# Stage 2 of a session-projection and state-space kernel: a predicated copy into the input tile, six input tiles, natural time order, loops written out

## The chip, the cores and the metric

The kernel runs on one core of one Trainium2 chip, as one launch. The metric is the device time of a launch in microseconds (us). "PE" is TensorE, "PEld" its weight loads, "DVE" VectorE, "ACT" ScalarE, "POOL" GpSimd, "SP" SyncE, which here issues every DMA.

## The reference

Two residual layers over x of shape (32 batches, 128 channels, 2048 times), f32:

```python
def _L0_cond_ref(x, session_ids, channel_counts, seq_lens, W_sess, b_sess, W2, b2):
    xm = x * cmask[:, :, None]
    h = jnp.einsum('bct,bch->bht', xm, W_sess[session_ids]) + b[:, :, None]
    h = jax.nn.gelu(h, approximate=False)
    out = jnp.einsum('bht,hs->bst', h, W2) + b2[None, :, None]
    return out * tmask[:, None, :]
...
def _L1_cond_ref(u, log_dt, C, log_A_real, A_imag, D, length):
    K = _get_kernel(log_dt, C, log_A_real, A_imag, Lq)      # 2048 taps per channel from 64 complex modes
    y = jnp.fft.irfft(uf * kf[None], n=n)[..., :Lq]         # causal convolution of u with K
    y = y + u * D[:, None]
    return y * mask[:, None, :]
x = x + _L0_cond_ref(...)
x = x + _L1_cond_ref(...)
```

## The kernel before, in words

**Setup** computes tables from the state-space parameters: powers of the modes (`l_re`, `l_im`, `z1`, `z2`), per-channel step coefficients (`turn_t`) and the first 256 taps of each channel's kernel (`taps`). The taps are written to a DRAM scratch, from which a Toeplitz block per channel is later loaded (`toep`).

**Stage 1** is the first layer, in 128 blocks of 512 times (`blocks_pe`, `gelus`, `blocks`, `blocks_pool`), and its loops are written out. PE makes the hidden units and the projection, ACT the GELU and the bf16 high half `g_hi`, DVE the low half `g_lo` and the time mask, POOL the mask itself and the residual sum (`add_x`, L445). That sum is written time-reversed within each 128 times and stored to `mid_scratch`.

**Stage 2** is the second layer, in 64 pairs of channels (GH = 2 channels, g = 0, 1). A tile of a pair holds on its 128 partitions 4 stretches of time by 32 batches, and in it 2 channels by 512 times. For pair j, in order:

- SP loads the input into `xt[j % 4]` (four slots that share the memory of `x_in`) and the Toeplitz blocks into `toep[j % 4]` (`load_group`, L362 and L365).
- POOL makes the mode powers `e32` (`powers`, L244, L246, L249: three operations) two pairs ahead, and `steps` (`step_matrices`, L256) one pair ahead.
- PE transposes the input (`turn`, L986) and the powers (`input_matrices`, L997); ACT and DVE split both into bf16 halves (L565, L852, L857); PE forms the inputs of the states (`state_inputs`), carries the states over four steps (`carry`, L1028) with DVE copying each result (`keep_states`, L847), applies the Toeplitz blocks (`local`: L973, L974, L975 with `toep` as the moving operand, twelve passes of 256 and twelve of 128 columns a pair), and adds what comes from the states (`from_state`, L1055, with `e32` as the moving operand).
- DVE multiplies the finished PSUM bank by the 0/1 mask of valid times into `y_m` (`mask_output`, L863). POOL adds the input, read time-reversed, into `o_sb` (`add_input`, L478). SP waits for that sum, stores it in four DMAs (L377), and only then loads the input of pair j + 4 into the slot that is free (L362).

No planner sets the order: each engine executes its program in order, and the orders are written out by hand in `pairs_pe`, `pairs_dve`, `pairs_pool`, `halves` and `store_pairs`. They are software-pipelined: in iteration j, PE transposes the input of pair j + 1 right after the first carry of pair j, and runs `from_state` of pair j - 1 in the middle and at the end. DVE masks the two channels of pair j - 1 in iteration j. Through `peeled`, the first and the last four pairs stand by themselves, and the 14 groups of four between them run in a hardware loop on each engine:

```python
def peeled(eng, count, body):
    body(0, True, False)
    with eng.Fori(1, count - 1) as i:
        body(i, False, False)
    body(count - 1, False, True)
```

## Time and profile before

| what | value |
|---|---|
| time, median of 3 runs (range) | 1061.97 us (1058.77 to 1062.93) |
| the profiled execution: its own time | 1058.46 us |
| its span, first to last instruction | 1056.7 us |
| PE, POOL, DVE, ACT busy, share of the span | 89%, 83%, 61%, 42% |
| granted TensorE clock, mean of the span | 0.973 of full speed |

Setup takes up to about 106 us, stage 1 up to about 509 us, a turn-over up to about 536 us, and stage 2 the rest. A share of the whole span is an average over these; what bounds a stage is to be read in the stage. Times of rows are in us from the start of the span.

### The profile page before, as it was taken

The numbers are of one execution on the slowest core, as the hardware profiler recorded it, in microseconds if no ns is written. First come the engines' busy times: TensorE is split into PE (matmuls) and PEld (weight loads), VectorE is DVE, ScalarE is ACT, GpSimd is POOL, SyncE is SP. The second block draws the span as 40 slices with busy tenths as digits, with TensorE's granted clock in tenths as the row PEclk, the third lists the DMA queues.
The fourth block names the chain that finished last, engine by engine and source line by source line (L and its number), as shares of the span: only waits on it lengthen the run. The fifth ranks groups of instructions, "written<-read, shape, count | busy, mean of one in ns | idle before, by whom it ended". The sixth has DMA issues, their size and how long they took to land.

```text
span 1056.7 us, 19714 instructions
## 1 busy us (share of the span) xinstructions
PE 937.6 (89%) x6192; PEld 668.7 (63%) x6218; DVE 644.9 (61%) x1087; ACT 441.9 (42%) x657; POOL 873.5 (83%) x701
## 2 busy tenths in 40 slices
PE   0020999999999999999799999999999999999997
PEld 0020644444444444444489899899998899899886
DVE  7999266666666666666355555555565555555554
ACT  2000488888888888888122222222222222222220
POOL 3901289999999999999879898999999899899984
PEclk9985799999999999999899999999999999999999
DMA  3000056666656666667736656665666556665664
GB/s 101 0 0 0 9 172 181 195 177 188 192 178 193 182 183 195 176 193 139 199 79 165 156 154 161 164 163 153 157 162 171 153 150 165 156 172 153 158 161 110
DMA packets 109987, 156.23 MB, mean 148 GB/s; under 512 B 15346, under 2 KB 52602, under 8 KB 109946
## 3 DMA queue, kind: packets, MB, share of 16 engines
q1 hardware_dynamic: 109946, 155.73, 54.0%
q8 instruction: 20, 0.33, 0.1%
q14 instruction: 21, 0.17, 0.1%
HBM read 88.39 MB, written 67.30 MB: 147 GB/s over the span
## 4 chain that ended last, share of the span: by engine, by line
PE 35%; POOL 30%; issue 13%; DVE 12%; ACT 5%; DMA 2%; POOLq 2%; SPq 1%; DVEq 0%; ACTq 0%
PE hid_ps L944 17%; POOL g L478 7%; POOL etmp L244 7%; POOL etmp L246 7%; POOL steps L256 5%; PE bank L953 4%; PE bank L954 4%; PE bank L952 3%; DVE g_lo L824 3%; POOL e L249 3%; ACT g_hi L553 2%; ACT hid_ps L549 2%; DVE hv L608 2%; DMA x_in<-mid_scratch 1%; PE hid_ps L1028 1%
## 5 line engine op out<-in xcount | busy, mean ns | idle before, releaser
L944 PE MATMUL hid_ps<-x_in,w_mask 128*128 128x512 f32 x512 | 244.7, 601 | 40.8 <-ACT w_mask L531 39.8
L824 DVE TENSOR_TENSOR g_lo<-hid_ps,g_hi 128x1024 bf16<-128x1024 f32 x128 | 156.7, 1224 | 158.5 <-ACT g_hi L553 155.2
L456 POOL TENSOR_SCALAR tmask<-time_row,batch_col 128x512 f32<-128x512 f32 x128 | 200.6, 1568 | 20.5 <-ACT batch_col L524 20.5
L565 ACT ACTIVATE u_hi<-hid_ps 128x512 bf16<-128x512 f32 x128 | 76.4, 597 | 334.1 <-PE hid_ps L986 334.1
L478 POOL TENSOR_TENSOR g<-mid_m,x_in 128x512 f32<-128x512 f32 x128 | 162.3, 1268 | 55.0 <-DVE mid_m L863 54.8
L549 ACT ACTIVATE hid_ps<-hid_ps,batch_col 128x512 f32<-128x512 f32 x256 | 169.2, 662 | 75.8 <-PE hid_ps L944 74.5
L445 POOL TENSOR_TENSOR mid_out<-mid_m,x_in 128x512 f32<-128x512 f32 x128 | 162.2, 1268 | 45.1 <-DVE mid_m L816 45.0
L944 PEld LDWEIGHTS hid_ps<-x_in,w_mask 128*128 128x128 f32 x512 | 98.5, 193 | 123.2 <-issue 105.3
L1028 PE MATMUL hid_ps<-s,steps 128*128 128x32 f32 (+1 forms) x1024 | 159.7, 279 | 1.5 <-DVE s L847 1.4
L1028 PEld LDWEIGHTS hid_ps<-s,steps 128*128 128x128 f32 x1024 | 134.0, 191 | 19.7 <-DVE s L847 14.5
L847 DVE TENSOR_SCALAR s<-hid_ps,flip 128x64 f32<-128x64 f32 (+1 forms) x320 | 106.1, 332 | 64.4 <-PE hid_ps L975 48.8
L852 DVE TENSOR_TENSOR u_lo<-hid_ps,u_hi 128x512 bf16<-128x512 f32 x128 | 88.5, 692 | 75.3 <-ACT u_hi L565 68.2
L553 ACT ACTIVATE g_hi<-hid_ps 128x1024 bf16<-128x1024 f32 x128 | 131.1, 1024 | 4.0
L1055 PE MATMUL bank<-e,s 128*128 128x256 f32 x512 | 132.6, 382 | 0.0
L973 PE MATMUL bank<-mid_out,u_hi 128*128 128x256 bf16 (+1 forms) x512 | 125.9, 246 | 0.0
L974 PE MATMUL bank<-mid_out,u_hi 128*128 128x256 bf16 (+1 forms) x512 | 125.8, 246 | 0.0
L975 PE MATMUL bank<-mid_out,u_lo 128*128 128x256 bf16 (+1 forms) x512 | 112.6, 246 | 0.0
L863 DVE TENSOR_TENSOR mid_m<-bank,omask 128x512 f32<-128x512 f32 x128 | 87.8, 686 | 33.1 <-PE bank L1055 29.7
L953 PE MATMUL bank<-g_hi,w2lo 128*128 128x512 bf16 x256 | 97.0, 379 | 1.4
L954 PE MATMUL bank<-g_lo,w2hi 128*128 128x512 bf16 x256 | 97.0, 379 | 0.0
L816 DVE SCALAR_TENSOR_TENSOR mid_m<-bank,b_col,tmask 128x512 f32<-128x512 f32 x128 | 94.9, 742 | 1.0 <-PE bank L954 1.0
L1055 PEld LDWEIGHTS bank<-e,s 128*128 128x128 f32 x512 | 87.4, 190 | 6.6
(155 smaller groups left out, 1427.9 us busy)
## 6 DMA issues: line engine op xcount, KB each, us to landing
x_in<-in_x_dram SPq DMA_DIRECT2D x128, 256.0 KB, 3.5
mid_scratch<-mid_out SPq DMA_DIRECT2D x64, 512.0 KB, 4.4
x_in<-mid_scratch SPq DMA_DIRECT2D x64, 512.0 KB, 4.4
out_dram<-g SPq DMA_DIRECT2D x256, 128.0 KB, 2.0
mid_out<-kernel_scratch SPq DMA_DIRECT2D x64, 256.0 KB, 4.7
w_raw<-in_L_cond_W_sess_dram SPq DMA_DIRECT2D x32, 128.0 KB, 3.5
w_raw<-in_L_cond_W_dram SPq DMA_DIRECT2D x1, 128.0 KB
kernel_scratch<-taps_half SPq DMA_DIRECT2D x8, 16.0 KB, 7.9
```

Of the source, the lines that this page charges most:

```text
L445: pool.tensor_tensor(mid_out[s][:, cols].rearrange("p (c t) -> p c t", t=T)[:, :, T - 1::-1], mid_m[u % 2][:, :].rearrange("p (c t) -> p c ...
L456: pool.tensor_scalar(tmask[u % 4][:, :], time_row[:, cols], batch_col[u // NBLK][:, 1:2], None, ALU.is_lt).then_inc(mask_ready, 1)
L478: pool.tensor_tensor(o_sb[s % 2][:, g, :, :].rearrange("p a (c t) -> p a c t", t=T), y_m[u % 2].rearrange("p a (c t) -> p a c t", t=T), xt ...
L549: act.activation(hid[:, h, :], hid[:, h, :], ACT.Gelu, bias=batch_col[u // NBLK][:, 2 + h:3 + h]).then_inc(gelu_done, 1)
L553: act.activation(g_hi[u % 4][:, :, :], hid[:, :, :], ACT.Copy).then_inc(g_high, 1)
L824: dve.tensor_tensor(g_lo[u % 4][:, :, :], hid_ps[u % 2][:, :, :], g_hi[u % 4][:, :, :], ALU.subtract).then_inc(g_low, 1)
L944: pe.matmul(o, w_mask[s][:, cols], x_in[s][:, q * BLK:(q + 1) * BLK], start=True, stop=True).then_inc(hid_ready, 1)
L953: pe.matmul(o, w2lo[:, h, :], g_hi[u % 4][:, h, :], start=False, stop=False)
L954: ins = pe.matmul(o, w2hi[:, h, :], g_lo[u % 4][:, h, :], start=False, stop=h == 1)
L973: pe.matmul(out_, left_hi, right_hi, start=start, stop=False, skip_group_check=skip)
L1028: ins = pe.matmul(v_ps[q % 2][:, g, dst * B:(dst + n) * B], step, s32[q % 4][:, g, src * B:(src + n) * B], start=False, stop=True, skip_gr ...
L1055: ins = pe.matmul(y_ps[q % 2 * 2 + g][:, a * SUP:(a + 1) * SUP], s32[q % 4][:, g, a * P:(a + 1) * P], rows, start=False, stop=True, skip_g ...
```

## The change

- The multiply by the mask (DVE) and the residual sum (POOL) become one `copy_predicated` on DVE: where the mask is set, y is copied from PSUM **over the input** in the tile `xt`. (The input's own contribution is in the taps already: to the tap at lag 0, the skip weight D and now also 1 are added, through `lag0` and `d_rows`.) `y_m` and `o_sb` are gone, and SP stores from `xt`.
- `xt` has six tiles in place of four; the two more use `mid_out[1]`. The input of pair j + 5 is loaded after pair j has been selected and the store of pair j - 1 has landed; the Toeplitz block of pair j + 4 after the stores of pair j are issued.
- Input and output keep natural time order. What was reversed in the data is now reversed in other operands: `e32` is written backwards by POOL, and PE reads `toep` and `e32` as moving operands with step -1. Setup writes `x1` and the halves of the taps backwards, and `state_inputs` swaps the halves of `b_hi` and `b_lo`.
- Stage 2 has no hardware loops; all 64 pairs are written out on every engine.
- Setup: the four DMAs of D leave the head of SP's queue for a place behind the first loads of x; POOL has two more memsets and four more selects before `consts`.

```diff
--- before
+++ after
@@ buffers @@
+        lag0 = sb("lag0", [P, 1])
...
         SLOTS, GH = 4, 2
-        xt = [x_in[s // 2][:, s % 2 * 1024:s % 2 * 1024 + 1024].rearrange(
-            "p (g a t) -> p g a t", a=2, g=GH) for s in range(SLOTS)]
+        TILES = 6
+        xt = [home[:, at * 1024:at * 1024 + 1024].rearrange("p (g a t) -> p g a t", a=2, g=GH)
+              for home in (x_in[0], x_in[1], mid_out[1]) for at in range(2)]
...
-        y_m = [mid_m[i][:, :].rearrange("p (a t) -> p a t", a=2) for i in range(2)]
-        o_sb = [g32[:, i, :, :].rearrange("p g (a t) -> p g a t", a=2) for i in range(2)]
@@ x_table and powers @@
-            link(eng.tensor_tensor(x1[:, rows, cols], tmp[0][:, 0:n, cols], tmp[1][:, 0:n, cols], ALU.add), True, s)
+            back = x1[:, 16 - rows.stop:16 - rows.start, cols][:, n - 1::-1, :]
+            link(eng.tensor_tensor(back, tmp[0][:, 0:n, cols], tmp[1][:, 0:n, cols], ALU.add), True, s)
...
-            eng.tensor_tensor(e32[q % 4][:, :, :, :], etmp[0][:, :, :, :], etmp[1][:, :, :, :],
+            eng.tensor_tensor(e32[q % 4][:, :, :, :][:, :, 15::-1, 15::-1], etmp[0][:, :, :, :], etmp[1][:, :, :, :],
                               ALU.add).then_inc(e_ready, 1)
@@ block.sync @@
-            for g in range(4):
-                sp.dma_start(d_rows[32 * g:32 * g + 1, :],
-                             d_in[g * 32:(g + 1) * 32].rearrange("(a n) -> a n", a=1)).then_inc(params_in, 16)
...
+            sp.wait_ge(consts, 1)
+            for g in range(4):
+                sp.dma_start(d_rows[32 * g + 15:32 * g + 16, :],
+                             d_in[g * 32:(g + 1) * 32].rearrange("(a n) -> a n", a=1)).then_inc(d_loaded, 16)
...
-            def store_pairs(i, first, last):
-                for q in range(PPI):
-                    j = i * PPI + q
-                    sp.wait_ge(o_ready, GH * j + GH)
-                    for k in range(KA):
-                        c0 = k * 2 * SUP
-                        sp.dma_start(out[:, bass.ds(GH * j, GH), c0:c0 + 2 * SUP],
-                                     o_sb[q % 2][k * B:(k + 1) * B, :, :, :].rearrange("b g a t -> b g (a t)")
-                                     ).then_inc(o_stored[q % 2], 16)
-                    if not last:
-
-                        load_group((i + 1) * SLOTS + q, q)
-            peeled(sp, NI2, store_pairs)
...
+            NPAIR = CH // GH
+            for j in range(SLOTS):
+                load_input(j)
+                load_kernel(j)
+            for j in range(SLOTS, TILES):
+                load_input(j)
+            for j in range(NPAIR):
+                sp.wait_ge(y_selected, GH * j + GH)
+                for k in range(KA):
+                    sp.dma_start(out[:, j * GH:j * GH + GH, k * 2 * SUP:(k + 1) * 2 * SUP],
+                                 xt[j % TILES][k * B:(k + 1) * B, :, :, :].rearrange("b g a t -> b g (a t)")
+                                 ).then_inc(o_stored[j % TILES], 16)
+                if j + SLOTS < NPAIR:
+                    load_kernel(j + SLOTS)
+                if j >= 1 and j - 1 + TILES < NPAIR:
+                    sp.wait_ge(o_stored[(j - 1) % TILES], 16 * KA * ((j - 1) // TILES + 1))
+                    load_input(j - 1 + TILES)
@@ block.gpsimd @@
-            for m in (ident[:, :], delta[:, :], zeros[:, :, :], taps[:, :, :]):
+            for m in (ident[:, :], delta[:, :], zeros[:, :, :], taps[:, :, :], d_rows[:, :], lag0[:, :]):
                 link(pool.memset(m, 0.0))
+            for g in range(4):
+                link(pool.affine_select(out=lag0[:, :], in_=lag0[:, :], compare_op=ALU.not_equal, fill=1.0,
+                                        base=-(32 * g + 15), pattern=[[0, 1]], channel_multiplier=1))
...
                 pool.tensor_tensor(
-                    mid_out[s][:, cols].rearrange("p (c t) -> p c t", t=T)[:, :, T - 1::-1],
-                    mid_m[u % 2][:, :].rearrange("p (c t) -> p c t", t=T),
-                    x_in[s][:, cols].rearrange("p (c t) -> p c t", t=T), ALU.add).then_inc(mid_added, 1)
+                    mid_out[s][:, cols], mid_m[u % 2][:, :], x_in[s][:, cols], ALU.add).then_inc(mid_added, 1)
...
-            def add_input(h, u):
...
-                pool.tensor_tensor(
-                    o_sb[s % 2][:, g, :, :].rearrange("p a (c t) -> p a c t", t=T),
-                    y_m[u % 2].rearrange("p a (c t) -> p a c t", t=T),
-                    xt[s][:, g, :, :].rearrange("p a (c t) -> p a c t", t=T)[:, :, :, T - 1::-1],
-                    ALU.add).then_inc(o_ready, 1)
...
-                    if not start:
-                        for g in range(GH):
-                            add_input(GH * (j - 1) + g, (GH * (q - 1) + g) % HPI)
-            peeled(pool, NI2, pairs_pool)
+            for i in range(NI2):
+                pairs_pool(i, i == 0, i == NI2 - 1)
@@ block.vector @@
-                one = slice(32 * g, 32 * g + 1)
-                tt(taps[one, :, 0], taps[one, :, 0], d_rows[one, :], ALU.add)
                 if g == 3:
+                    dve.wait_ge(d_loaded, 16 * 4)
+                    stt(taps[:, :, 0], d_rows[:, :], lag0[:, 0:1], ALU.add, taps[:, :, 0], ALU.add)
...
-            def mask_output(h, u):
+            def select_output(h, u):
                 dve.wait_ge(y_done, h + 1)
-                wait(dve, o_ready, h - 1)
-                dve.tensor_tensor(y_m[u % 2], y_ps[u % 4][:, :].rearrange("p (a t) -> p a t", a=2),
-                                  omask[:, :, :], ALU.mult).then_inc(y_masked, 1)
+                dve.copy_predicated(xt[h // GH % TILES][:, h % GH, :, :], omask[:, :, :].bitcast(I32),
+                                    y_ps[u % 4][:, :].rearrange("p (a t) -> p a t", a=2)).then_inc(y_selected, 1)
@@ block.tensor @@
                 if g == 0:
-                    pe.wait_ge(xt_loaded[s], 16 * i + 16)
+                    pe.wait_ge(xt_loaded[tile], 16 * (h // GH // TILES) + 16)
...
-                three(y[:, o:o + SUP], u_hi[k][:, 0, cols], u_lo[k][:, 0, cols], t[:, g, 0, :], t[:, g, 1, :],
+                hi, lo = t[:, g, 0, :][:, SUP - 1::-1], t[:, g, 1, :][:, SUP - 1::-1]
+                three(y[:, o:o + SUP], u_hi[k][:, 0, cols], u_lo[k][:, 0, cols], hi, lo,
                       start=a == 0, stop=False, skip=True)
...
-                rows = e32[q % 4][:, g, :, :].rearrange("p a r -> p (a r)")
+                rows = e32[q % 4][:, g, :, :].rearrange("p a r -> p (a r)")[:, SUP - 1::-1]
```

Three places of the programs show what moves, as they stand in program order. On **POOL**, in the peeled first four pairs (an `x2` is one row for two instructions; `g` is `o_sb`, `mid_m` is `y_m`), before:

```order
L478 TENSOR_TENSOR g<-mid_m,x_in 128x512 [waits y_masked] x2
L256 TENSOR_TENSOR steps<-delta,turn_t 128x512 [waits state_added]
L244 TENSOR_TENSOR etmp<-l_re,z 128x512 [waits e_ready,y_done]
L246 TENSOR_TENSOR etmp<-l_im,z 128x512
L249 TENSOR_TENSOR e<-etmp 128x512 [waits e_step]
```

and now:

```order
L250 TENSOR_TENSOR steps<-delta,turn_t 128x512 [waits state_added]
L238 TENSOR_TENSOR etmp<-l_re,z 128x512 [waits e_ready,y_done]
L240 TENSOR_TENSOR etmp<-l_im,z 128x512
L243 TENSOR_TENSOR e<-etmp 128x2x256 [waits e_step]
```

The two sums of each pair are gone, and four operations of six are left. On **DVE**, one iteration of the pairs (`s` is `s32`, the copied states; the masking rows are `mid_m<-bank,omask`), before:

```order
L847 TENSOR_SCALAR s<-hid_ps,flip 128x2x32 [waits state_added]
L857 TENSOR_TENSOR b_lo<-hid_ps,b_hi 128x512 [waits b_high]
L847 TENSOR_SCALAR s<-hid_ps,flip 128x2x32 [waits state_added]
L852 TENSOR_TENSOR u_lo<-hid_ps,u_hi 128x512 [waits u_high]
L863 TENSOR_TENSOR mid_m<-bank,omask 128x512 [waits o_ready,y_done]
L847 TENSOR_SCALAR s<-hid_ps,flip 128x2x96 [waits state_added]
```

and now:

```order
L831 TENSOR_SCALAR s<-hid_ps,flip 128x2x32 [waits state_added]
L841 TENSOR_TENSOR b_lo<-hid_ps,b_hi 128x512 [waits b_high]
L831 TENSOR_SCALAR s<-hid_ps,flip 128x2x32 [waits state_added]
L836 TENSOR_TENSOR u_lo<-hid_ps,u_hi 128x512 [waits u_high]
L846 COPY_PREDICATED mid_out<-omask,bank 128x512 [waits y_done]
L831 TENSOR_SCALAR s<-hid_ps,flip 128x2x96 [waits state_added]
```

The predicated copy stands exactly where the multiply stood, and no longer waits for POOL. On **SP**, one pair's stores and loads (`g` is `o_sb`), before:

```order
L377 DMA out_dram<-g 32x2x512 [waits o_ready]
L377 DMA out_dram<-g 32x2x512 x3
L362 DMA x_in<-mid_scratch 128x1024
L365 DMA mid_out<-kernel_scratch 128x4x256
```

and now:

```order
L374 DMA out_dram<-x_in 32x2x512 [waits y_selected]
L374 DMA out_dram<-x_in 32x2x512 x3
L362 DMA mid_out<-kernel_scratch 128x4x256
L357 DMA x_in<-mid_scratch 128x1024 [waits o_stored0]
```

The stores wait for DVE in place of POOL; the load of the input comes last, behind a wait for the store of the pair before, and is the load of the pair after the one that it was.

## Rows read from the trace of the kernel before

**Rows 1.** Windows of 32 us, of stage 1 and of stage 2: busy time by engine, with counts.

```profile
256.00:288.00 32.00, 31.89 (x107) 14.49 (x108) 19.64 (x22) 26.52 (x37) 29.80 (x22) 1.00 0.62 185
864.00:896.00 32.00, 31.87 (x282) 29.10 (x282) 18.51 (x39) 7.17 (x12) 29.30 (x24) 1.00 0.61 163
```

**Rows 2.** Timeline (start us, us): weight loads of a pair's first `from_state`, three stretches.

```profile
536.02 0.73 PEld L1055 LDWEIGHTS bank<-e,s 128*128 128x128 f32 x4
...
544.10 0.73 PEld L1055 LDWEIGHTS bank<-e,s 128*128 128x128 f32 x4
...
815.23 0.73 PEld L1055 LDWEIGHTS bank<-e,s 128*128 128x128 f32 x4
...
823.29 0.73 PEld L1055 LDWEIGHTS bank<-e,s 128*128 128x128 f32 x4
...
832.38 0.73 PEld L1055 LDWEIGHTS bank<-e,s 128*128 128x128 f32 x4
...
1037.99 0.73 PEld L1055 LDWEIGHTS bank<-e,s 128*128 128x128 f32 x4
```

**Rows 3.** Waits in stage 2 (545:1056): us in total, times, longest.

```profile
PEld hid_ps L1028 <- DVE s L847: 13.2, 61, 0.3
PEld hid_ps L986 <- issue: 6.1, 16, 1.0
PE hid_ps L986 <- DMA x_in<-mid_scratch: 4.1, 8, 1.1
```

**Rows 4.** Chain of waits around one late transpose (start us, us, what).

```profile
820.27 1.28 POOL g L478
...
823.80 5.29 DMA x_in<-mid_scratch
...
829.22 0.65 PE hid_ps L986 x4
```

**Rows 5.** Groups of stage 2 (545:1056), POOL: busy us, mean ns, idle before and releaser.

```profile
L478 POOL TENSOR_TENSOR g<-mid_m,x_in 128x512 f32<-128x512 f32 x126 | 159.7, 1268 | 50.6 <-DVE mid_m L863 50.4
L249 POOL TENSOR_TENSOR e<-etmp 128x512 f32<-128x512 f32 x60 | 76.1, 1269 | 4.7
```

**Rows 6.** Timeline of DVE in one pair (start us, us, idle before).

```profile
809.88 0.42 DVE L847 TENSOR_SCALAR s<-hid_ps,flip 128x192 f32<-128x192 f32 x1 [0.69 <-PE hid_ps L975]
810.85 0.69 DVE L863 TENSOR_TENSOR mid_m<-bank,omask 128x512 f32<-128x512 f32 x1 [0.55 <-PE bank L1055]
811.73 0.28 DVE L847 TENSOR_SCALAR s<-hid_ps,flip 128x64 f32<-128x64 f32 x1 [0.19 <-PE hid_ps L1028]
```

**Rows 7.** Timeline of PE and PEld at the same time: `from_state`, `local`, `carry`.

```profile
809.68 1.04 PE L1055 MATMUL bank<-e,s 128*128 128x256 f32 x4
...
810.56 0.27 PE L973 MATMUL bank<-mid_out,u_hi 128*128 128x256 bf16 x1
...
811.05 0.64 PE L1028 MATMUL hid_ps<-s,steps 128*128 128x96 f32 x4
...
812.99 0.53 PEld L1028 LDWEIGHTS hid_ps<-s,steps 128*128 128x128 f32 x4
```

**Rows 8.** Page, groups of the whole run: POOL's sum in stage 1.

```profile
L445 POOL TENSOR_TENSOR mid_out<-mid_m,x_in 128x512 f32<-128x512 f32 x128 | 162.2, 1268 | 45.1 <-DVE mid_m L816 45.0
```

**Rows 9.** Timeline of the end: SP, POOL, DVE.

```profile
1050.08 4.37 SPq L377 DMA_DIRECT2D out_dram<-g  x8
1050.21 2.48 POOL L478 TENSOR_TENSOR g<-mid_m,x_in 128x512 f32<-128x512 f32 x2 [0.15 <-DVE mid_m L863]
1050.30 0.69 DVE L863 TENSOR_TENSOR mid_m<-bank,omask 128x512 f32<-128x512 f32 x1 [0.17 <-PE bank L1055]
```

**Rows 10.** Timeline of setup: SP, POOL, DVE.

```profile
5.51 1.16 SPq L295 DMA_DIRECT2D d_rows<-in_L_cond_D_dram  x4
...
7.13 0.79 POOL L412 MEMSET s<- 128x64 f32 x4
...
10.70 0.17 DVE L614 CAST onehot<-sid 8x32 f32<-8x32 int32 x1 [0.36 <-DMA olen_i<-in_itok_B_dram]
```

More of the change, by code:

```diff
@@ L186, in session_and_state_space_layer @@
         mid_stored = [[sem(f"mid_stored{i}_{j}") for j in range(2)] for i in range(2)]
-        xt_loaded = [sem(f"xt_loaded{i}") for i in range(SLOTS)]
+        xt_loaded = [sem(f"xt_loaded{i}") for i in range(TILES)]
         toep_loaded = [sem(f"toep_loaded{i}") for i in range(SLOTS)]
@@ L194, in session_and_state_space_layer @@
         y_done = sem("y_done")
-        y_masked = sem("y_masked")
-        o_ready = sem("o_ready")
-        o_stored = [sem(f"o_stored{i}") for i in range(2)]
+        y_selected = sem("y_selected")
+        o_stored = [sem(f"o_stored{i}") for i in range(TILES)]
         b_made = sem("b_made")
@@ L327, in store_kernel @@
                     for half in range(2):
[L328 removed]
+                        sp.dma_start(bass.AP(tensor=kpad_dram.tensor, offset=(g * 32 * 2 + half) * KPAD,
                                               ap=[[16, 16], [2 * KPAD, 32], [1, 16]]),
@@ L383, in _ @@
-            peeled(sp, NI2, store_pairs)
-            for s in range(2):
-                sp.wait_ge(o_stored[s], 16 * KA * CH // GH // 2)
+                sp.dma_start(toep[j % SLOTS].rearrange("p g c t -> p (g c) t"),
+                             src[:, j * 2 * GH:(j + 1) * 2 * GH, :]).then_inc(toep_loaded[j % SLOTS], 16)
+            NPAIR = CH // GH
[4 more added lines that the diff above has]
+                load_input(j)
@@ L387, in _ @@
+            for s in range(TILES):
+                sp.wait_ge(o_stored[s], 16 * KA * ((NPAIR - 1 - s) // TILES + 1))
         @block.gpsimd
@@ L491, in pairs_pool @@
                     j = i * PPI + q
-                    start, end, end2 = first and q == 0, last and q == PPI - 1, last and q >= PPI - 2
+                    end, end2 = last and q == PPI - 1, last and q >= PPI - 2
                     if not end:
@@ L496, in pairs_pool @@
                         powers(pool, j + 2, q + 2)
-                    if not start:
-                        for g in range(GH):
-                            add_input(GH * (j - 1) + g, (GH * (q - 1) + g) % HPI)
-            peeled(pool, NI2, pairs_pool)
-            for g in range(GH):
-                add_input(CH - GH + g, HPI - GH + g)
+            for i in range(NI2):
+                pairs_pool(i, i == 0, i == NI2 - 1)
         @block.scalar
@@ L586, in _ @@
                 input_high(g, g)
-            peeled(act, NI2, halves)
+            for i in range(NI2):
+                halves(i, i == 0, i == NI2 - 1)
         @block.vector
@@ L802, in kernel_taps @@
                 dve.wait_ge(taps_copied, g + 1)
-                one = slice(32 * g, 32 * g + 1)
-                tt(taps[one, :, 0], taps[one, :, 0], d_rows[one, :], ALU.add)
                 if g == 3:
-                    link(dve.tensor_copy(taps_half[:, 0, :, :], taps[:, :, :]))
-                    tt(taps_half[:, 1, :, :], taps[:, :, :], taps_half[:, 0, :, :], ALU.subtract, s=kernel_ready)
+                    dve.wait_ge(d_loaded, 16 * 4)
+                    stt(taps[:, :, 0], d_rows[:, :], lag0[:, 0:1], ALU.add, taps[:, :, 0], ALU.add)
+                    back = taps[:, :, :][:, :, 15::-1]
+                    link(dve.tensor_copy(taps_half[:, 0, :, :], back))
+                    tt(taps_half[:, 1, :, :], back, taps_half[:, 0, :, :], ALU.subtract, s=kernel_ready)
                     dve.drain().then_inc(tables_ready, 1)
@@ L890, in pairs_dve @@
                     if not start:
-                        mask_output(h - 1, u + 3)
-            peeled(dve, NI2, pairs_dve)
+                        select_output(h - 1, (u - 1) % HPI)
+            for i in range(NI2):
+                pairs_dve(i, i == 0, i == NI2 - 1)
             for g in range(GH):
-                mask_output(CH - GH + g, HPI - GH + g)
+                select_output(CH - GH + g, HPI - GH + g)
         @block.tensor
@@ L977, in turn @@
             def turn(i, h, u):
-                s, g = u // GH, u % GH
+                g, tile = h % GH, h // GH % TILES
                 if g == 0:
-                    pe.wait_ge(xt_loaded[s], 16 * i + 16)
+                    pe.wait_ge(xt_loaded[tile], 16 * (h // GH // TILES) + 16)
                 wait(pe, u_low, h)
@@ L985, in turn @@
                         o = (c * 2 + a) * P
-                        ins = pe.transpose(up_ps[:, o:o + P], xt[s][:, g, a, c * T:(c + 1) * T], ident[:, :])
+                        ins = pe.transpose(up_ps[:, o:o + P], xt[tile][:, g, a, c * T:(c + 1) * T], ident[:, :])
                 ins.then_inc(u_turned, 1)
@@ L1036, in local @@
                 if a == 0:
-                    wait(pe, y_masked, GH * j + g - 3)
+                    wait(pe, y_selected, GH * j + g - 3)
                     if g == 0:
@@ L1093, in pairs_pe @@
                     local(i, j, q, 1, 1)
-            peeled(pe, NI2, pairs_pe)
+            for i in range(NI2):
+                pairs_pe(i, i == 0, i == NI2 - 1)
             for g in range(GH):
```

38 lines of the change are left out of this document (12 added, 26 removed).

## Prediction

> **What bounds the kernel now.** I read the windows first, since the shares of the page mix stages. In stage 1 and in stage 2 alike PE is busy for 31.9 of 32 us, and POOL for 29.8 and 29.3 [rows 1]. So two engines are nearly full, and the question for stage 2, which this change is about, is which of them sets the pair. The columns of matmul time are modelled, so I took the period from starts instead: the first `from_state` of a pair begins at 536.02 in iteration 1 and at 1037.99 in iteration 62 [rows 2]. That is 61 periods in 501.97 us, 8.23 us each. Single periods are not all alike: 536.02 to 544.10 is 8.08, 815.23 to 823.29 is 8.06, and 823.29 to 832.38 is 9.09 [rows 2]. Most undisturbed pairs take 8.07, and none is shorter. A floor that many pairs meet exactly, while PE shows no gap, is PE's own program of one pair; what lies above it is waiting. 61 x 8.07 is 492.3, so the waiting is **9.7 us**.
>
> What PE waits for stands in the waits of stage 2 [rows 3]. The transposes of the input (L986) wait 6.1 us for "issue" (16 times) and 4.1 for the DMA of the input (8 times). The two together, 10.2, are the 9.7 seen from the other side. The 13.2 us for DVE at L1028 come once in each pair, 0.2 us at a time, and so are inside the 8.07. The chain of waits shows how an input comes late [rows 4]: POOL's sum at 820.27 frees the slot and the output, SP issues four stores, at 823.80 it issues the load, which takes 5.29 us, and at 829.22 the transpose starts, 0.13 us after the landing. It is that iteration which took 9.09. The row called "issue" is thus, I take it, mostly the same late input, where the profile did not see the release.
>
> **The change part by part.**
>
> *POOL's sums.* 2 x 1.268 us a pair leave POOL [rows 5]; 7.4 us of work in 8.07 become 4.9. By itself that gives nothing, since PE has the floor: POOL sat idle 50.6 us before these sums [rows 5]. What matters is that they stand between the mask and the store.
>
> *The input's slot.* In the changed kernel DVE selects pair j, SP issues its four stores, a Toeplitz load, and the input load of pair j + 5, into a tile whose store went out a pair ago. Against before this load is earlier by POOL's sum (1.27), later by the Toeplitz load ahead of it (some 0.6, as between two issues), and due one pair later (8.07). The margin, which is about zero now [rows 4], becomes some 8.7 us, more than the whole 5.29 of the slow load. All of this waiting goes: **-9.7 us**. Next in line is nothing that waits longer than what the 8.07 holds. The added wait of SP on the store of the pair before has only that load and the next stores behind it, and comes a full pair after that store was issued.
>
> *The predicated copy.* No row shows one. The nearest is the multiply that it replaces, with the same mask, the same PSUM bank and the same 512 columns: 0.69 us [rows 6]. The far end is POOL's two-operand pass over 512, 1.27 [rows 5]; below 0.69 I see no reason for a gain. I take 0.69. At 1.27 it would still be hidden: the first copy of a pair has 0.69 us of idle DVE behind it, before the copy of states at 809.88; the second starts at 810.85 and would end at 812.12, so the states wanted at 811.73 would be ready at 812.4, and PE's carry that uses them starts at 812.99 [rows 6, 7]. Cost 0, up to about 1.4 us for the first and 1.8 for the second. The wait of DVE for POOL falls away, off the path.
>
> *Moving operands with step -1.* No PE row reads backwards. PE's rows forwards: four f32 passes of 256 columns in 0.88 us (809.68 to 810.56), and three bf16 passes of 256 with three of 128 in 0.49 (810.56 to 811.05) [rows 7]. A pair has 8 of the first kind (1.76) and 24 of the second (1.96), so 3.7 of its 8.07 us become backward reads. The bounds: nothing, as on POOL, where a sum that writes backwards takes 1268 ns [rows 8], one that reads backwards 1268 and one that does neither 1269 [rows 5]; and bf16 at the pace of f32 columns (0.22 for 256), which is 1.96 us a pair. I take nothing, since all three POOL rows agree and a step of one element stays next door. The Trainium skill leans the same way but for one passage. It speaks of VectorE; by it, carried over to PE, the sum would be that of the rival below. POOL's rows, which are no PE either, do not show it.
>
> *Loops written out.* The back edge costs PE nothing now: the period 815.23 to 823.29 contains one and has 8.06 [rows 2]. Nor should streamed code cost: pairs 0 to 3 are written out already and show 8.08 [rows 2], and stage 1, wholly written out, runs at 31.89 of 32 [rows 1]. 0. The skill's "Runtime: NRT & Kernel Launch", section "Instruction fetch mechanics", says that a taken branch out of the window stalls for a fetch; it would promise something here, and the trace doesn't bear it out for PE.
>
> *Stage 1.* POOL's sum writes forwards, same 1268 ns; PE-bound; 0. The taps of D are one operation fewer, under cover of PE.
>
> *The end.* POOL's last sum ends at 1052.69 and the last four stores follow; DVE was done at 1050.99 [rows 9]. The stores now follow DVE: **-1.7 us**, and 0.6 less if the copy takes 1.27.
>
> *Setup.* DVE, which carries setup, waits 0.36 us for the last table, behind the D loads (1.16 us of SP) [rows 10]. Those move back: **-0.4**. POOL's two memsets and four selects, some 0.15 to 0.2 us each, put `consts` from 7.9 to about 9, still before 10.3. 0.
>
> **The sum** against the profiled execution: 1058.46 - 9.7 - 1.7 - 0.4 = 1046.7. That execution is 3.5 us below the median of the three runs. Late inputs vary from run to run and would vanish, other scatter would stay; I add a third of the distance: **1048.0 us**, 1.3% below 1061.97.
>
> **The rivals.** About 0.5% (5.3 us) is what a measurement of this kernel can tell from no change; below 1056.7 is faster, above 1067.3 slower.
>
> 1. *Backward reads slow PE* (ends slower). Nothing covers it, as PE is the floor. At bf16 on the pace of f32: 1.96 x 64 = 125 us, so 1172. At a quarter more on both kinds: 0.93 x 64 = 60, so 1106; that is the rule of the skill's microarchitecture page, applied here. It eats the whole gain from 11.8/64 = 0.18 us a pair, 5% on 3.7 us, on. For it: no PE row shows the case. Against: POOL's rows. 0.10, of which 0.04 for the rule.
> 2. *The wait is replaced* (no change). PE stands as long as before, now for its written-out code, or for a Toeplitz load, which no longer comes with an input. Some 7 to 10 us remain: 1054 to 1058. Against: the written-out stretches, and the Toeplitz load goes out no later than before. 0.11.
> 3. *DVE becomes the bound.* With a copy of 2.5 us, twice the far end, DVE's 4.7 us a pair (18.51 in 32, rows 1) become 8.4, over the floor by 0.3: 1066 or more. Against: the same three streams. 0.04.
> 4. *More than the waits goes.* POOL's accesses leave, ACT or DVE answer sooner, and the 13.2 us at L1028 shrink [rows 3]: down to 1034. These waits are on chains of operations of fixed length. 0.04.
>
> The forecast keeps 0.71.
>
> **How the numbers follow.** The forecast's own range is 1044 to 1053: less by 2 if the "issue" rows hold more, more by 2 to 4 if a few late inputs stay or the runs scatter as before. To leave out no more than 2 in 10 I reach up into rival 2, to 1059, and down a little to 1042. Faster: 0.71 + 0.04 + half of rival 2, 0.80. No change: the rest of rival 2 and the small sizes of the others, 0.08. Slower: 0.12.
>
> **What would show it.** Right: starts of the first `from_state` 8.07 apart through all of stage 2, some 492 us from the first to the 62nd; no wait of L986's transposes for a DMA; POOL busy for about 20 of 32 us in stage 2; the copy at 0.6 to 0.8 us; the span ending about 4 us after the last select. A copy above 1.4 us, or PE's passes in `local` more than 0.11 us apart, would show a rival. Wrong: a period above 8.15 in most pairs, or a new releaser in front of PE.

## The result, and the profile after

| what | before | after |
|---|---|---|
| median, 4 runs each on one chip (range) | 1060.50 us (1058.77 to 1062.93) | 1047.89 us (1046.3 to 1049.5) |
| ratio, 95% interval | | 0.988 (0.985 to 0.991) |
| the profiled execution: own time, span | 1058.46, 1056.7 | 1049.17, 1047.4 |
| PE, POOL, DVE busy, share of the span | 89%, 83%, 61% | 89%, 69%, 62% |
| granted clock, mean of the span | 0.973 | 0.972 |

The kernel is faster by 12.6 us, 1.2%; 1048.0 was forecast. The four times of after come as two pairs, 1046.3 and 1046.6 at a mean granted clock of 0.975, 1049.2 and 1049.5 at 0.972; the profiled execution is of the second pair. The profiled executions lie 9.3 us apart, and each part below is counted against that. The windows of [rows 1] in the kernel after:

```profile
256.00:288.00 32.00, 32.00 (x108) 14.25 (x107) 20.26 (x22) 26.51 (x38) 29.89 (x22) 1.00 0.58 180
864.00:896.00 32.00, 32.00 (x288) 29.28 (x287) 19.25 (x40) 7.17 (x12) 20.16 (x16) 1.00 0.63 172
```

PE (the first pair of figures) stays full, now 288 matmuls in stage 2 where it had 282; POOL (the fifth) fell from 29.30 to 20.16 us. The weight loads that [rows 2] show (now L1040), first, an undisturbed stretch in the middle, and the 62nd:

```profile
537.84 0.73 PEld L1040 LDWEIGHTS bank<-e,s 128*128 128x128 f32 x4
...
812.28 0.73 PEld L1040 LDWEIGHTS bank<-e,s 128*128 128x128 f32 x4
...
820.35 0.73 PEld L1040 LDWEIGHTS bank<-e,s 128*128 128x128 f32 x4
...
1030.21 0.73 PEld L1040 LDWEIGHTS bank<-e,s 128*128 128x128 f32 x4
```

61 periods in 492.37 us, 8.07 each. Of before's 61 periods 29 are longer than 8.12; now none is, and the shortest is 8.07 in both kernels. The waits of PE and PEld in stage 2 (545:1047; us in total, times, longest) are this one row where [rows 3] had three, the transposes (now L970) being gone from it:

```profile
PEld hid_ps L1012 <- DVE s L831: 17.6, 61, 0.3
```

The groups that replace those of [rows 5, 8] (busy us, mean ns, idle before; the third is stage 1's sum on the page of the whole run):

```profile
L846 DVE COPY_PREDICATED x_in<-omask,bank 128x512 f32<-128x512 int32 x86 | 63.3, 736 | 21.1 <-PE bank L1040 21.0
L243 POOL TENSOR_TENSOR e<-etmp 128x512 f32<-128x512 f32 x60 | 76.1, 1269 | 4.7
...
L446 POOL TENSOR_TENSOR mid_out<-mid_m,x_in 128x512 f32<-128x512 f32 x128 | 164.0, 1282 | 44.0 <-DVE mid_m L800 43.9
```

The copy takes 736 ns. The powers, now written backwards, take what they took. Where the 9.3 us went, counted between starts of PE's weight loads in the two traces:

| stretch | before | after | difference |
|---|---|---|---|
| start to the first hidden unit of stage 1 | 106.33 | 106.59 | +0.3 |
| stage 1, to its last hidden unit | 395.76 | 396.12 | +0.4 |
| turn-over, to the first `from_state` | 33.93 | 35.13 | +1.2 |
| **61 periods of stage 2** | 501.97 | 492.37 | **-9.6** |
| the rest, to the end of the span | 18.71 | 17.19 | -1.5 |

Each column is one execution. The +0.4 of stage 1 and the +1.2 of the turn-over are no larger than what separates executions of kernels that have the same instructions there, as the section on the clock shows.

### The profile page after: what moved, and what is told of

It reads as the page before. It is cut to its first block, busy times and chain, and to the rows that moved or that the text cites. A ratio compares the mean times of both kernels' runs of the same rounds, so it can differ in the third digit from the quotient of the medians.

```text
span 1047.4 us, 16991 instructions
## 1 busy us (share of the span) xinstructions
PE 936.1 (89%) x6218; PEld 668.0 (64%) x6218; DVE 648.1 (62%) x1084; ACT 441.9 (42%) x657; POOL 721.8 (69%) x579
## 4 chain that ended last, share of the span: by engine, by line
PE 86%; DVE 10%; issue 1%; ACT 1%; DMA 1%; POOL 1%; SPq 0%; DVEq 0%; POOLq 0%; ACTq 0%
PE hid_ps L928 21%; PE hid_ps L1012 11%; PE bank L1040 11%; PE hid_ps L970 6%; PE bank L936 5%; PE bank L937 5%; PE bank L938 5%; PE bank L958 4%; PE bank L959 4%; PE bank L957 4%; PE hid_ps L981 3%; PE hid_ps L957 2%; PE hid_ps L959 2%; PE hid_ps L958 2%; DVE hv L591 2%; DVE mid_out L591 1%
## 5 line engine op out<-in xcount | busy, mean ns | idle before, releaser
L238 POOL TENSOR_TENSOR etmp<-l_re,z 128x512 f32<-128x512 f32 x64 | 88.7, 1386 | 88.8 <-PE bank L1040 88.8
L250 POOL TENSOR_TENSOR steps<-delta,turn_t 128x512 f32<-128x512 f32 x64 | 66.8, 1044 | 97.9 <-PE hid_ps L1012 97.9
L1040 PE MATMUL bank<-e,s 128*128 128x256 f32 x512 | 132.6, 382 | 0.0
L936 PE MATMUL bank<-g_hi,w2hi 128*128 128x512 bf16 x256 | 97.0, 379 | 1.2 <-DVE mid_m L800 1.2
```

Of the source, the lines that this page charges most:

```text
L936: pe.matmul(o, w2hi[:, h, :], g_hi[u % 4][:, h, :], start=h == 0, stop=False)
L1040: ins = pe.matmul(y_ps[q % 2 * 2 + g][:, a * SUP:(a + 1) * SUP], s32[q % 4][:, g, a * P:(a + 1) * P], rows, start=False, stop=True, skip_g ...
```

## The experiments

"Before" and "after" name the kernels; a ratio is to before on the same chip, with its 95% interval. The experiments ran on several chips, so two of them are compared by their ratios, or by the periods in their traces. "Waiting" is the time from the first to the 62nd `from_state` less 61 x 8.07: 9.7 us in before, 0.1 in after. The medians of before on the chips of the experiments were 1058.3 to 1058.5 us, so the medians below stand some 2 us lower beside the 1060.50 above than the ratios do.

### Only the loops written out, on the kernel before

```diff
-            body(0, True, False)
-            with eng.Fori(1, count - 1) as i:
-                body(i, False, False)
-            body(count - 1, False, True)
+            for i in range(count):
+                body(i, i == 0, i == count - 1)
```

> The kernel before with the hardware loops of stage 2 written out on every engine and nothing else. My theory (the gain is the late input tile, and the back edges cost PE nothing): no change against before, 1059 to 1062 us, the 61 periods of the first from_state still near 8.23 us on average with single ones up to 9, and PE's waits for L986 near 10 us in total. Rival (the loops were the gain, the 16 waits called issue being branch or register work): 1050 to 1053 us, periods of 8.07 to 8.1.

1056.92 us, 0.9991 (0.997 to 1.0012); waiting 7.7. Of the waits in stage 2, those of the transposes (here L984):

```profile
PEld hid_ps L984 <- DMA x_in<-mid_scratch: 6.4, 15, 1.0
PE hid_ps L984 <- DMA x_in<-mid_scratch: 3.6, 10, 0.9
```

Written-out code is worth nothing that can be measured: 1.0 stands within the interval. But the row "issue" of [rows 3] is gone and its time stands under the DMA: what the profile could not attribute in a hardware loop was the late input.

### Only the lead of the input load, two ways, on the kernel before

The load of the input (and of the Toeplitz block) issued ahead of the four stores of the pair, not behind them, everything else as before:

```diff
                     sp.wait_ge(o_ready, GH * j + GH)
+                    if not last:
+                        load_group((i + 1) * SLOTS + q, q)
                     for k in range(KA):
...
-                    if not last:
-
-                        load_group((i + 1) * SLOTS + q, q)
```

> The kernel before, loops kept, with SP issuing the two loads of a pair ahead of its four stores. The input then starts some 2 us earlier. My theory: the late inputs all but vanish, periods of 8.07 to 8.12, 1050 to 1053 us, that is 8 to 10 us under before. Rival (loop and register work of PE): no change, 1059 to 1062. Rival (the load is slow because it shares the DMA engines with the stores, so an earlier start is lost): the load takes 6 to 7 us and half of the gain or less is seen.

1048.76 us, 0.9914 (0.9893 to 0.9935); waiting 0.1. And six input tiles with the loops written out, while mask, POOL's sum and the reversed order stay:

```diff
+        TILES = 6
+        xt = [home[:, at * 1024:at * 1024 + 1024].rearrange("p (g a t) -> p g a t", a=2, g=GH)
+              for home in (x_in[0], x_in[1], mid_out[1]) for at in range(2)]
...
+                    if j + TILES < CH // GH:
+                        load_input(j + TILES)
```

> The kernel before with written-out loops and six input tiles, so that the input is loaded two pairs earlier; the mask, POOL's sum and the reversed layouts stay. My theory: periods of 8.07, about 9.7 us under before, 1050 to 1052 us; of the change's gain only the 1.5 to 1.7 us of the end is missing. Rival (POOL's sum itself holds PE back, through the mask or the shared memory): 1056 or more.

1048.74 us, 0.9914 (0.9889 to 0.9938); waiting 0.2. Either way to an earlier load takes all of the waiting, with POOL as full as before (83% busy in both) and no predicated copy. Moving three lines gives 0.9% of the change's 1.2%. Both kernels have 18.7 us behind the 62nd `from_state`, like before, where after has 17.2: that part of the gain needs the new end.

### After with five tiles, in three orders of SP

The change with one tile fewer, so that the load after pair j is that of pair j + 4, as in before, and no longer that of j + 5:

```diff
-        TILES = 6
+        TILES = 5
...
```

> The changed kernel with five input tiles in place of six: an input is loaded one pair nearer to its use, as far ahead as in the kernel before, but without POOL's sum in front of the stores (1.3 us earlier) and with the Toeplitz load ahead of it (0.6 us later). My theory: it is close to the edge, with some late inputs at most: 1048 to 1053 us, the mean period 8.07 to 8.15. Rival (what counted was POOL's sum leaving the path, not the tiles): exactly as the changed kernel, 1046 to 1049, no period above 8.1. Rival (tiles alone count): as late as before, 1055 to 1060.

**1059.99 us**, 1.0014 (1.0002 to 1.0026): a miss, the whole gain gone. Waiting 13.3. The waits of stage 2 that name a DMA:

```profile
PEld hid_ps L970 <- DMA x_in<-mid_scratch: 6.2, 11, 1.0
PE hid_ps L970 <- DMA x_in<-mid_scratch: 4.3, 10, 0.8
PEld hid_ps L970 <- DMA mid_out<-mid_scratch: 3.8, 4, 1.8
PE hid_ps L970 <- DMA mid_out<-mid_scratch: 3.0, 3, 1.6
```

The chain of waits through one of them (start us, us, what):

```profile
849.73 0.76 DVE x_in L846
...
852.30 0.45 SPq L362
852.75 0.04 issue
852.79 6.26 DMA x_in<-mid_scratch
859.05 0.04 issue
859.10 0.66 PE hid_ps L970 x4
```

It is the chain of [rows 4] with POOL's sum cut out and a Toeplitz load (L362) put in: from the end of DVE's copy (850.49) to the issue of the input load 2.3 us, then 6.26 to the landing. Two kernels with five tiles and another order of SP show which of the two it is. The input load ahead of the Toeplitz load, still behind the stores:

```diff
+                if j >= 1 and j - 1 + TILES < NPAIR:
+                    sp.wait_ge(o_stored[(j - 1) % TILES], 16 * KA * ((j - 1) // TILES + 1))
+                    load_input(j - 1 + TILES)
                 if j + SLOTS < NPAIR:
                     load_kernel(j + SLOTS)
-                if j >= 1 and j - 1 + TILES < NPAIR:
-                    sp.wait_ge(o_stored[(j - 1) % TILES], 16 * KA * ((j - 1) // TILES + 1))
-                    load_input(j - 1 + TILES)
```

> The changed kernel with five tiles, the input load behind the four stores as in the first run with five tiles, but ahead of the Toeplitz load (issued some 0.5 us earlier, and not sharing the DMA engines with it at its start). Theory (the Toeplitz load in front is what ate the time that POOL's sum gave back): the load takes about 4.4 us again in place of 5.4, mean period 8.07 to 8.12, 1047 to 1052 us. Rival (the stores in front are what counts): still 8.2 or more, 1055 to 1060.

1048.91 us, 0.9907 (0.9876 to 0.9938); waiting 0.5. And the same two statements ahead of the stores as well:

> The changed kernel with five tiles, as in the run before, but with the input load ahead of the four stores and of the Toeplitz load (some 2.3 us earlier, and not behind other transfers). Theory (an input is late when its load is issued less than about 5.5 us ahead of its transpose, whatever the number of tiles): the late inputs vanish, mean period 8.07 to 8.09, 1047 to 1050 us. Rival (with five tiles something else holds PE, such as the wait of SP for the store of the pair before): still 8.2 or more, 1055 to 1060.

1047.82 us, 0.9901 (0.9879 to 0.9922); waiting 0.1. So one place in SP's queue decides over 11 us (by the ratios, 1.0014 against 0.9907). The first of these two has the lead and the order of before, less POOL's sum of 1.27 us: that alone is enough too, as long as no Toeplitz load eats it. What the place does to the transfer stands in the DMA part of each page (KB each, median us from issue to landing). Input load ahead of the stores, five tiles:

```profile
x_in<-mid_scratch SPq DMA_DIRECT2D x52, 512.0 KB, 3.9
```

Behind the stores, ahead of the Toeplitz load:

```profile
x_in<-mid_scratch SPq DMA_DIRECT2D x52, 512.0 KB, 4.8
```

Behind both, five tiles (the one that lost the gain):

```profile
x_in<-mid_scratch SPq DMA_DIRECT2D x52, 512.0 KB, 5.4
```

The same 512 KB land in 3.9, 4.8 or 5.4 us by what was issued ahead of them. The Trainium skill, "DMA: Bandwidth & Descriptors", section "Queues, rings and completion order", has the descriptors of one queue consumed in the order of issue on each DMA engine; these three rows agree with it.

### After with the predicated copy done twice, and three times

The copy has the same operands each time, so the output does not change; DVE's work does.

```diff
+                link(dve.copy_predicated(xt[h // GH % TILES][:, h % GH, :, :], omask[:, :, :].bitcast(I32),
+                                         y_ps[u % 4][:, :].rearrange("p (a t) -> p a t", a=2)))
                 dve.copy_predicated(xt[h // GH % TILES][:, h % GH, :, :], omask[:, :, :].bitcast(I32),
                                     y_ps[u % 4][:, :].rearrange("p (a t) -> p a t", a=2)).then_inc(y_selected, 1)
```

> The changed kernel with each predicated copy made twice, the second after the first has finished (the same result). DVE has then 1.5 to 1.6 us where it had 0.74, twice a pair. Theory (the copy is hidden up to about 1.4 us for the first of a pair and 1.8 for the second): at most a few tenths late in a pair, 1048 to 1056 us, periods 8.07 to 8.2. Rival (DVE is close to the path, and any time added to it shows in full): 2 x 0.8 x 64 = 100 us more, 1150.

1053.98 us, 0.9957 (0.9937 to 0.9977): +0.10 us in every pair, waiting 5.9.

> Each predicated copy three times, some 2.4 us in place of 0.74. Theory: past what is hidden; the states for the carry come some 0.8 to 1.5 us late in each pair, periods near 9 to 9.6, 1105 to 1145 us. If the cover were much larger than I read from the rows, it would stay at 1048 to 1060.

1108.03 us, 1.0463 (1.044 to 1.0486): +0.92 a pair. PE's waits in 545:1047 with three copies (the carry is L1016 here; both rows tell of the same stretches):

```profile
PEld hid_ps L1016 <- DVE s L831: 65.2, 112, 0.9
PE hid_ps L1016 <- DVE s L831: 38.5, 56, 0.7
```

A copy of 0.74 us more costs 0.1 a pair, and the next 0.74 cost 0.82: the cover ends just below 1.5 us, and what is late beyond it is the copy of states for `carry`. That is the place that the prediction read from [rows 6, 7], and nearly the size: by its cover (1.4 us for the first copy of a pair, 1.8 for the second) two copies, 1.5 us, would cost 0.1, and three, 2.3 us, 0.9 + 0.5; measured 0.10 and 0.92. The 0.5 of the second copy did not come.

### After with POOL's iota back at its old place

This tests the term of setup, which did not come (below). POOL's new memsets and selects stand behind the other constants, not ahead of them:

```diff
-            for m in (ident[:, :], delta[:, :], zeros[:, :, :], taps[:, :, :], d_rows[:, :], lag0[:, :]):
+            for m in (ident[:, :], delta[:, :], zeros[:, :, :], taps[:, :, :]):
...
+            for m in (d_rows[:, :], lag0[:, :]):
+                link(pool.memset(m, 0.0))
+            for g in range(4):
+                link(pool.affine_select(out=lag0[:, :], in_=lag0[:, :], compare_op=ALU.not_equal, fill=1.0,
```

> The changed kernel with POOL's two new memsets and four new selects moved from the front of its setup to its end, so that its iota over 2048 runs at 3.7 to 5.5 us again, as before the change, and not at 5.3 to 7.2. Theory (while the iota runs, a one-source DVE operation from SBUF to SBUF does not finish): DVE's first operation ends with the iota at about 5.5 us, none later takes over 1 us, and the cast to onehot starts at about 10.4 us in place of 10.78. Rival (the long pair of DVE operations at 5.7 us has another cause): they stay 1.4 us long. The total moves by 0.4 us, below what can be measured.

One execution: 1048.1 us, before 1057.05 beside it. Its DVE in setup:

```profile
4.22 1.33 DVE L590 TENSOR_SCALAR ex<-expin 128x65 f32<-128x65 f32 x1 [4.22 <-DMA cc<-in_L_cond_C_dram]
5.59 0.20 DVE L588 TENSOR_SCALAR ex<-ex 128x65 f32<-128x65 f32 x1
...
10.42 0.17 DVE L599 CAST onehot<-sid 8x32 f32<-8x32 int32 x1
```

The cast that stands at 10.70 in [rows 10] comes at 10.42, and stage 1 begins at 106.08, 0.5 us before after's 106.59. One execution says nothing of so little in the total, but both times in the trace moved as expected. The first operation ends with the iota at its old place, as it does in before (4.45 to 5.55, 1.10 us).

### After with PE kept busy through setup's end and the turn-over

In after's trace PE has a low granted clock twice: around the start of stage 1, and in the turn-over, which took 1.2 us more there than in before's. This kernel adds matmuls whose result nobody reads: 290 in place of 40 at the end of PE's setup, and 11, 5 and 5 among the first transposes of stage 2.

```diff
-            keep_clock(bank[5][:, 0:2 * CH], w2hi[:, :, :].rearrange("p a c -> p (a c)"), 40)
+            keep_clock(bank[5][:, 0:2 * CH], w2hi[:, :, :].rearrange("p a c -> p (a c)"), 290)
...
             input_matrices(0, 0)
+            keep_clock(bank[7][:, :], g_hi[0][:, 0, :], 11)
             for g in range(GH):
                 turn(0, g, g)
+                keep_clock(bank[7][:, :], g_hi[0][:, 0, :], 5)
```

> The changed kernel with matmuls that nobody reads put into PE's idle time, to keep its clock up: 290 in place of 40 while DVE makes the tables (66 to 105 us), and 11 and twice 5 in the turn-over before stage 2 (516 to 522 us). Theory (PE at 1.2 GHz from about 106 to 125 us and from 518 to 528 us is on the path in both places): 3 to 6 us less in setup and 2 to 4 in the turn-over, 1038 to 1044 us, and the runs closer together. Rival (there PE waits for ACT, DVE and DMA, so its clock costs little): 1045 to 1048.

**1044.63 us**, 0.987 (0.9849 to 0.9891), the lowest median of all, though its ratio can't be told from after's 0.988. On the same chip the kernel with five tiles and the input load first, which also waits for nothing in stage 2, took 1047.82, so 3.2 us more. It lies between the two expected ranges, and so decides for neither of them by itself; the trace says more. The turn-over's window (the figure behind POOL's is the granted clock, 0.50 being 1.2 GHz and 1.00 2.4 GHz) in this kernel:

```profile
504.00:540.00 36.00, 31.98 (x238) 23.00 (x237) 14.77 (x28) 5.97 (x10) 27.71 (x23) 1.00 0.46 152
```

and in the kernel after, whole and in stretches:

```profile
504.00:540.00 36.00, 28.30 (x181) 19.87 (x180) 13.04 (x24) 6.83 (x11) 25.92 (x22) 0.86 0.47 158
...
515.00:518.00 3.00, 0.94 (x6) 0.43 (x4) 0.69 (x1) 0.60 (x1) 3.00 (x4) 1.00 0.88 224
518.00:521.00 3.00, 1.30 (x5) 0.90 (x6) 0.69 (x1) 0.60 (x1) 2.92 (x3) 0.55 0.95 297
521.00:524.00 3.00, 2.71 (x14) 1.97 (x14) 0.69 (x1) 0.60 (x1) 2.92 (x4) 0.50 1.08 384
524.00:527.00 3.00, 2.40 (x12) 1.94 (x11) 0.70 (x2) 0.00 (x0) 1.20 (x1) 0.50 1.07 375
527.00:530.00 3.00, 3.00 (x27) 2.75 (x24) 0.98 (x2) 0.78 (x2) 0.00 (x0) 0.75 0.32 124
```

and in the kernel before:

```profile
524.00:527.00 3.00, 2.40 (x23) 1.96 (x21) 0.93 (x3) 0.60 (x1) 0.56 (x1) 0.93 0.41 128
```

and in after with the copy done twice, whose program up to there is after's:

```profile
524.00:527.00 3.00, 3.00 (x31) 2.92 (x31) 1.17 (x3) 0.64 (x2) 0.00 (x0) 1.00 0.86 330
```

PE is little busy at 515:521, and the granted clock falls to 0.50. In before it is back at 0.93 in 524:527, in after only in 527:530 and then at 0.75. With PE kept busy it stays at 1.00: the turn-over takes 32.16 us, not 35.13. So against that execution of after the low clock costs 3.0 us.

The later return is no property of the change. One execution of each kernel, counted as in the table of the result (us; mean granted clock of 504:540):

| kernel | stage 1 | turn-over | clock |
|---|---|---|---|
| before | 395.76 | 33.93 | 0.91 |
| before, loops written out | 394.95 | 33.62 | 0.91 |
| before, loads first | 394.90 | 34.71 | 0.86 |
| before, six tiles | 394.65 | 34.58 | 0.86 |
| after | 396.12 | 35.13 | 0.86 |
| after, copy twice | 394.66 | 33.75 | 0.91 |
| after, copy thrice | 395.55 | 36.08 | 0.81 |
| after, PE kept busy | 394.51 | 32.16 | 1.00 |

After, copy twice and copy thrice have the same instructions up to the first `from_state`, and their turn-overs take from 33.75 to 36.08 us; among before and its variants both short and long ones occur. The turn-over goes with the granted clock, and the clock differs from execution to execution. Loads under way do not explain it either: with the copy twice 330 GB/s were moved in 524:527 at a clock of 1.00, and before with its loads first moved 15 GB/s there at 0.56. What decides when the clock returns stays open.

In setup the added matmuls end at 94.8 us, and PE then idles till 106.5. The 33rd hidden weight load comes at 140.32, not 142.02, 1.7 earlier, but no gain of these matmuls is shown by that: the kernel with the copy twice, which has none of them, is there at 140.56. The granted clock tells the same (106 to 126 us: 0.68 in after, 0.73 in these two). Here PE kept busy:

```profile
106.00:126.00 20.00, 19.49 (x276) 13.76 (x277) 2.45 (x2) 8.90 (x13) 4.49 (x3) 0.73 0.03 8
```

and here the copy twice:

```profile
106.00:126.00 20.00, 19.39 (x275) 13.68 (x276) 2.45 (x2) 8.77 (x13) 4.61 (x3) 0.73 0.03 8
```

A last kernel lengthened the matmuls of setup to 375 and gave half of the last four stores to ACT's queue:

> The changed kernel with matmuls nobody reads in PE's idle time as in the run before, 375 in place of 290 in setup so that they reach up to the first block, and the last pair's four stores shared between the queues of SP and ACT. Expected against the run with 290: up to 1 us less in setup and 0.5 to 1 us less at the end: 1042.5 to 1044.5 us. If the last stores are bound by their landing and not by their issue, nothing is gained at the end.

1044.91 us, 0.9875 (0.9848 to 0.9901): no further gain that can be measured. In its trace the rest behind the 62nd `from_state` is 16.8 us, 0.4 less than after's.

## Why the prediction was right

Point by point, against the working in its own order:

- **Late input, -9.7.** Measured -9.6, and both parts of the reading held: the floor of 8.07 (the shortest period in both kernels), and "issue" as a late input. Two kernels that make nothing but the load earlier (in before itself) give this and no more.
- **The margin of "some 8.7 us"** was right in its size (one whole pair) and wrong in its rest. It took off POOL's 1.27 us and charged 0.6 for the issue of the Toeplitz load, which would leave five tiles at about +0.6. They came out at 13.3 us of waiting. In the trace of after, from the ninth pair on, an input lands 6.5 to 8.7 us before its transpose starts, 8.2 in the median; less one period of 8.07, that is about nothing. What failed is the transfer's own time: the step kept the landing at what before shows (4.4 us median, 5.29 in the slow case [rows 4]), but behind a 256 KB load it is 5.4 to 5.5. In the order that the change gives SP, the sixth tile carries the whole gain: what POOL's sum gives, the Toeplitz load ahead takes back and more.
- **POOL's sums, 0** in the pairs: right. With them in place, six tiles take 492.42 us for the 61 periods, without them 492.37.
- **Predicated copy, 0**: 736 ns for 0.69 taken, and the cover was right in place and size (twice, thrice).
- **Backward moving operands, 0**: right. PE in one pair of after (start us, us; the passes of `local`, then `carry`):

```profile
817.75 0.27 PE L957 MATMUL bank<-mid_out,u_hi 128*128 128x256 bf16 x1
817.86 0.27 PE L958 MATMUL bank<-mid_out,u_hi 128*128 128x256 bf16 x1
...
818.08 0.22 PE L957 MATMUL bank<-mid_out,u_hi 128*128 128x128 bf16 x1
...
818.25 0.58 PE L1012 MATMUL hid_ps<-s,steps 128*128 128x32 f32 x4
...
823.54 1.04 PE L1040 MATMUL bank<-e,s 128*128 128x256 f32 x4
824.42 0.27 PE L957 MATMUL bank<-mid_out,u_hi 128*128 128x256 bf16 x1
```

  The passes of 256 stand 0.11 us apart, and three with three of 128 take 0.50 (817.75 to 818.25), for 0.49 in [rows 7]. The four f32 passes of `from_state` take 0.88 (823.54 to 824.42), as there. And the six tiles on before, which read forwards, have the same period as after. The first rival, 0.10 of the chances, is out. With it goes the rate for pairs of words that the prediction took from the Trainium skill, "Vector Engine (DVE) Microarchitecture Reference", section "Measured stream behaviour on trn2", and carried over from VectorE to PE. That a backward stream is one of such pairs was the prediction's own step. For PE the measurement decides: these backward operands have no price.
- **Loops written out, 0**: right (1056.92). Packets on the instruction queue rose from 20 to 51, and no wait shows. The second rival, a wait that takes the place of the old one, is out for the change as it is. With five tiles it would have been true.
- **DVE the bound**: out, at 736 ns. But the third rival's price was too low: it puts 1066 on a copy of 2.5 us, and 2.3 us (thrice) gave 1108. Its sum is also off: 4.7 + 2 x (2.5 - 0.69) is 8.3, not 8.4. The reckoning by DVE's busy sum missed that the copy of states waits behind the copy long before DVE is full.
- **More than the waits goes**: out. The waits of PE on DVE grew, from 13.2 [rows 3] to 17.6 us, inside an unchanged period.
- **The end, -1.7**: measured -1.5. The last copies end 4.15 us before the span does, the stores being in between; before had 4.0 us after POOL's sum. The two kernels of before that only load earlier keep 18.7 us for the stretch behind the 62nd `from_state`, so the gain is that of the new end.

```profile
1041.01 4.01 SPq L374 DMA_DIRECT2D out_dram<-x_in  x8
...
1041.66 1.59 DVE L846 COPY_PREDICATED x_in<-omask,bank 128x512 f32<-128x512 int32 x2 [0.68 <-PE bank L1040]
```

- **Setup, -0.4**: wrong, +0.3. The first half of the step held in the main: with the iota at its old place the cast comes 0.28 us earlier than in before (10.42 for 10.70). The second half failed: it costed POOL's six new operations at 0 because `consts` was not late. They have another effect, which takes 0.36 us back (10.78): POOL's iota over 2048 columns starts at 5.34 us in place of 3.67, and DVE's tensor-scalar operations that run meanwhile end with it:

```profile
5.48 0.23 DVE L594 SCALAR_TENSOR_TENSOR ex<-ex 128x65 f32<-128x65 f32 x1
5.74 1.49 DVE L588 TENSOR_SCALAR ex_i<-ex 128x65 int32<-128x65 f32 x1
5.85 1.41 DVE L586 TENSOR_SCALAR ex<-ex 128x65 f32<-128x65 f32 x1
...
10.78 0.17 DVE L597 CAST onehot<-sid 8x32 f32<-8x32 int32 x1
```

- **Stage 1 and turn-over, 0**: the two executions show +0.4 and +1.2, and neither is shown to come from the change: both are within what executions of like kernels differ by (33.6 to 36.1 us for the turn-over, 394.7 to 396.1 for stage 1). What the working did not have is a term for the clock of the turn-over, which makes the turn-over differ by over 2 us from one execution to another.
- **The sum**, 1046.7 against the profiled execution, compares with 1049.17: 2.5 us too low, of which 1.6 are turn-over and stage 1, 0.7 setup and the rest the end. The 1.3 added for scatter, and a profiled execution that lay 1.3 above after's median, made up for it. So the -11.8 of the change were right within 1 us by their mechanisms, and that the median was hit within 0.1 us is luck.

## What to carry to other kernels

A period that many iterations meet exactly, while the mean lies above it, gives the size of the waiting before any wait is named, and here also the gain. Look then at the whole path from the last use of a buffer to its next landing, and at what is queued ahead of the load, since one transfer more in front can cost as much as a compute step taken out. Before a redesign, try the load a few lines earlier: that alone was worth 0.9%, of the 1.2% of the whole change. And before a microsecond is put down to a change, see how far the same stretch differs between executions that have the same instructions in it: here the turn-over did by 2.3 us.

## What the runs showed of the hardware beyond what was expected

- **A POOL iota holds some DVE operations.** DVE's tensor-scalar operations on 65 columns, 0.20 us otherwise, took 1.49 and 1.41 us and ended within 0.1 us of the iota (5.34 + 1.84 = 7.18). With the iota at its old place it was the first of them, 1.33 us, and in before 1.10. The Trainium skill, "Advanced Engine Details and Errata", section "VectorE Performance Modes", says that two-port VectorE instructions and GpSimd's block each other, since they share VectorE's second SBUF port. The rows of the tensor-scalar operations agree; a scalar-tensor-tensor at 5.48, within the same iota, took its usual 0.23.
- **A load's place in the queue is worth up to 1.6 us of its landing** (3.9 to 5.5 for the same 512 KB), and of two kernels that differ by it alone the time differs by 11 us.
- **A reversed moving operand costs PE nothing**, for bf16 passes of 128 and 256 columns (0.50 us for three of each, 0.49 forwards) and for f32 passes of 256 columns (four in 0.88 us either way).
- **A granted clock of 0.50 outlasts the idle stretch before it, and not always by as much**: in after PE was busy 2.71 us of the 3 in 521:524 and still had 0.50 in 524:527, while another execution of the same instructions had 1.00 there. The turn-over took 32.2 and 32.9 us at a mean clock of 1.00, 33.6 to 33.9 at 0.91, 34.6 to 35.1 at 0.86 and 36.1 at 0.81.
